# Stops for GpSimd's DMAs, and batches of tiles, in a graph network kernel

## The chip, the cores and the metric

The kernel runs on one core of a Trainium2 chip. A core has five engines that work side by side, each on its own list of instructions: TensorE (PE in the profile; its weight loads are PEld), VectorE (DVE), ScalarE (ACT), GpSimd (POOL) and SyncE (SP). They meet only at semaphores. Data moves by DMA, which any of several engines issues. The metric is the device time of one execution in microseconds (us), lower is better; the time of a kernel is the median of several runs.

## The reference

12,500 nodes with 32 features, 400,000 edges, each with a source, a destination, 16 attributes and a weight. Node features are normalised, go four times through an edge network with a GRU, and then once through a weighted sum over neighbours:

```
h = relu(layernorm(x))
edge_mats = (edge_attr_16 @ W_bond + b_bond).reshape(-1, 32, 32)
for _ in range(4):                                   # STEPS
    msg = einsum('eij,ej->ei', edge_mats, h[dst])
    agg = segment_sum(msg, src, num_segments=12500)
    h = gru_cell(agg, h, W_ih, W_hh, b_ih, b_hh)
x = x + h
h = relu(layernorm(x))
norm = deg_inv_sqrt[src] * edge_weight * deg_inv_sqrt[dst]
x = x + segment_sum(h[src] * norm[:, None], dst, 12500)
```

`deg_inv_sqrt` is 1/sqrt of how many edges end in a node, and 0 where none does. All is float32.

## The kernel before, in words

The 400,000 edges are 3,125 tiles of 128. The kernel has these stages, one after another.

**Sort.** In 125 iterations of 25 tiles, each of five passes of five tiles, the edges are put into the order of their nodes. For each tile TensorE adds up, in `nextf`, how many edges of each key have come so far, and looks the next free place of each edge up in it. So a tile needs the state that the tiles before it left. The five tiles of a pass go in batches, which the table `BATCHES` names: tiles 0 and 1, 2 and 3, and 4. For each batch TensorE waits until ScalarE has copied the state of the batch before (`nfs[k]`, called next_free in the profile, line 709, semaphore `s_nf`), adds the batch's own tiles and reports (`s_add`), and ScalarE copies again. Inside a batch, VectorE makes good for tiles that share keys: its compare on line 827 has a tile against itself and the ones before it in the batch, so a batch of two has one compare of 128x128 and one of 128x256. VectorE then multiplies the looked-up places out (lines 819 and 839), and from them comes the place of each edge. GpSimd scatters the edges to their places in DRAM, one software DMA for a tile of 128 rows of 21 numbers, 25 to an iteration (`scatter`, line 868). Before number 8 and number 16 of them it waits until all that it has issued in this buffer have landed (`s_sc`); the first scatters of an iteration don't wait for those of the iteration before, which has the other buffer.

**Steps.** Each of the four steps goes through 202 blocks of 16 tiles, two blocks (`GI`) to a group. GpSimd gathers the 32 features of each edge's node from DRAM, one software DMA for a tile (line 1121, called h_rows in the profile). VectorE spreads them (`spread_h`, line 1167, h_by_quarter) and masks the edges' attributes (line 1159, a_masked); TensorE makes outer products of the two (line 1307, outer), eight pairs of tiles to a block; ScalarE copies each pair out of PSUM (line 1353, outer_sums); TensorE weighs the sums of the group before in between (line 1275, msg_psum), VectorE scans them (line 1176), TensorE turns them, and they are stored in DRAM. Orders between the engines are written out by hand as semaphores. In GpSimd's loop there are these waits:

- `s_rec`, `s_hb`: the block's edges are loaded, and VectorE has spread the block that had this buffer before (there are four buffers, `RB`);
- `s_t` at tile 0: TensorE has made the outer products of the block two before;
- `s_hg` of the block before, at tile 0: all 16 of its gathers have landed;
- `s_hg` of the block itself, at tile 8 (`HALF`): its first eight have landed.

**Node update.** After the last block of a step, GpSimd gathers the sums of the nodes, 14 groups (`NG`) of seven (`GB`), in one row of 98 software DMAs, `s_g[g]` counting those of a group (line 1131, outer_sums in the profile). VectorE takes each group as it comes (`aggregate`, lines 1232 to 1236), TensorE and ScalarE make the gates (line 1368 is ScalarE's copy of what TensorE turned), VectorE ends the GRU (`update`, lines 1247 to 1252), and SyncE writes the new features. A group can't be updated before the one ahead of it is.

**Messages and node sums.** The last layer: GpSimd scatters 3,232 tiles of weighted rows (line 1607), and TensorE sums them by node.

`hold(engine)` makes an engine finish the waits that stand before it, ahead of what follows.

## Time and profile before

| | us |
|---|---|
| median of 3 runs | 32239.18 |
| lowest and highest | 32210.18, 32266.37 |
| the profiled execution | 32224.82 |
| its span | 32223.3 |
| GpSimd busy | 19241.9 (60%) |
| TensorE busy, matmuls | 18135.7 (56%) |
| VectorE busy | 12345.3 (38%) |
| ScalarE busy | 6407.7 (20%) |

The profile is one execution, taken by the hardware's profiler. The span is the time from its first instruction to its last. An engine's busy time leaves out waits, register instructions and the issue of DMAs by other queues; for GpSimd a software DMA is shown with the time that GpSimd itself spends on it, not with the transfer. No engine is busy all of the time: they take turns in waiting for each other, and what each waits for is in the views of waits and in the brackets of a timeline. "issue" is a wait for nothing that the profile shows, and "remote" one whose releasing semaphore event matches no recorded end of work on this core.

### The profile page before, as it was taken

How to read it: one execution, taken by the hardware profiler on the slowest of the kernel's cores; microseconds unless marked ns; L12 is line 12 of the kernel's file. 1: busy time of each engine (PE TensorE's matmuls, PEld its weight loads, DVE VectorE, ACT ScalarE, POOL GpSimd, SP SyncE). 2: the span in 40 equal slices, each digit the busy share in tenths (PEclk: the TensorE clock that was granted, in tenths of full speed). 3: DMA queues.
4: the chain of work that ended last, by engine and by line, in shares of the span. 5: the costliest groups of instructions: out<-in, count | busy, mean ns of one | idle time of the engine just before them, and what ended most of it. 6: DMA issues, size and time to landing. Idle time of an engine off the chain costs nothing. (4 is left out here: it accounts for less than half of the span.)

```text
span 32223.3 us, 273443 instructions
## 1 busy us (share of the span) xinstructions
PE 18135.7 (56%) x73252; PEld 11508.4 (36%) x73253; DVE 12345.3 (38%) x18995; ACT 6407.7 (20%) x11838; POOL 19241.9 (60%) x19883
## 2 busy tenths in 40 slices
PE   5555555477776667777757777766777772000004
PEld 4333333244444444444434444434444441000003
DVE  7666666433333333333333333333333333111113
ACT  4222222222222112222212222212222221000000
POOL 2555555566666556666656666655666665777772
PEclk5666666688888878888878888878888885555555
DMA  2222222211111111111111111111111111222224
GB/s 92 87 87 87 87 87 87 55 28 29 28 29 28 26 26 28 29 28 29 28 25 28 29 28 29 28 25 27 29 29 28 28 29 36 55 55 55 55 55 124
DMA packets 2423092, 1449.77 MB, mean 45 GB/s; under 512 B 1772222, under 2 KB 2253003, under 8 KB 2404168
## 3 DMA queue, kind: packets, MB, share of 16 engines
q1 hardware_dynamic: 720484, 980.18, 10.2%
q0 software_dynamic: 635936, 335.84, 6.3%
q10 hardware_dynamic: 1066560, 132.51, 2.7%
q8 instruction: 40, 0.66, 0.0%
q14 instruction: 72, 0.58, 0.0%
HBM read 1035.83 MB, written 411.12 MB: 45 GB/s over the span
## 5 line engine op out<-in xcount | busy, mean ns | idle before, releaser
L1121 POOL DMA_INDIRECT h_rows<-h_table,rec x12928 | 12228.4, 946 | 7801.5 <-issue 4831.6
L1307 PE MATMUL outer<-a_masked,h_by_quarter 128*128 128x272 f32 x25856 | 8228.8, 447 | 5938.1 <-DVE h_by_quarter L1167 5938.1
L1307 PEld LDWEIGHTS outer<-a_masked,h_by_quarter 128*128 128x128 f32 x25856 | 5498.7, 219 | 10031.8 <-issue 8919.7
L1275 PE MATMUL msg_psum<-outer_sums,w_bond_blocks 128*128 128x512 f32 x13736 | 7633.3, 645 | 0.0
L1353 ACT COPY outer_sums<-outer 128x544 f32<-128x544 f32 x6464 | 3957.3, 612 | 15701.0 <-PE outer L1307 12080.8
L868 POOL DMA_INDIRECT edges_by_node<-row,place x3125 | 3001.1, 960 | 2593.1 <-DVE row L792 1205.0
L1607 POOL DMA_INDIRECT messages_by_bucket<-ms,ix x3232 | 3423.9, 1059 | 1143.7 <-issue 1119.5
L1159 DVE TENSOR_TENSOR a_masked<-rec,gates 128x4352 f32<-128x4352 f32 x808 | 3781.6, 4680 | 21.8 <-DMA rec<-edges_by_node 21.8
L1167 DVE TENSOR_TENSOR h_by_quarter<-h_rows,gates 128x2048 f32<-128x2048 f32 x808 | 1848.7, 2288 | 4420.4 <-DMA h_rows<-h_table,rec 4289.5
L1275 PEld LDWEIGHTS msg_psum<-outer_sums,w_bond_blocks 128*128 128x128 f32 x13736 | 2889.9, 210 | 881.9 <-issue 221.9
L1176 DVE TENSOR_TENSOR_SCAN scan<-carry_flags,scan,msg_psum 128x512 f32<-128x512 f32 x404 | 517.0, 1280 | 5625.9 <-issue 3446.6
L654 PE MATMUL nextf<-o_hi,o_lo 128*128 128x98 bf16 x3125 | 533.8, 245 | 2306.6 <-ACT next_free L709 1329.1
L661 PE MATMUL plook<-next_free,ot_f 128*128 128x98 f32 x6250 | 1447.4, 369 | 0.5
L1588 PE MATMUL pgb<-ident_f,gsp_by_chunk_of_tile 128*128 128x128 f32 x404 | 109.8, 427 | 2315.1 <-DVE gsp_by_chunk_of_tile L1512 1632.8
L654 PEld LDWEIGHTS nextf<-o_hi,o_lo 128*128 128x128 bf16 x3125 | 335.6, 122 | 2741.0 <-issue 2693.3
L1521 DVE COPY weights_psum<-rec 128x16 f32<-128x16 f32 x202 | 39.1, 194 | 3173.0 <-DMA messages_by_bucket<-ms,ix 2637.6
L661 PEld LDWEIGHTS plook<-next_free,ot_f 128*128 128x128 f32 x6250 | 1212.9, 265 | 29.5 <-issue 1.7
L1582 PE MATMUL pgt<-ident_f,gl 128*128 128x128 f32 x404 | 109.3, 426 | 1939.3 <-DMA gl<-g_by_chunk 1596.6
L1196 DVE TENSOR_TENSOR node_d<-node_d,scan_t_psum 128x98 f32<-128x98 f32 x396 | 102.5, 259 | 2835.7 <-PE scan_t_psum L1284 1616.7
L709 ACT COPY next_free<-nextf 128x98 f32<-128x98 f32 x1875 | 444.7, 237 | 3495.7 <-remote 2475.4
L827 DVE SCALAR_TENSOR_TENSOR junk<-key_row,key_f,constants_psum 128x128 bf16<-128x128 f32 (+1 forms) x3125 | 1049.8, 396 | 2.1 <-issue 2.1
L839 DVE TENSOR_TENSOR slots_times_bucket<-plook,o_hi 128x490 f32<-128x490 f32 x625 | 413.1, 661 | 1475.4 <-remote 1356.4
(273 smaller groups left out, 13113.4 us busy)
## 6 DMA issues: line engine op xcount, KB each, us to landing
h_rows<-h_table,rec POOLq DMA_INDIRECT x12928
key_row<-source_keys SPq DMA_DIRECT2D x125, 1600.0 KB
rec<-edges_by_node SPq DMA_DIRECT2D x1010, 168.0 KB
carry_flags<-carry_flags SPq DMA_DIRECT2D x505, 256.0 KB
chunk_sums<-scan_t ACTq DMA_DIRECT2D x1616, 64.0 KB
low_key_row<-source_low_keys SPq DMA_DIRECT2D x126, 800.0 KB
mr<-messages_by_bucket SPq DMA_DIRECT2D x220, 392.0 KB, 3.0
messages_by_bucket<-zeros SPq DMA_DIRECT2D x125, 689.5 KB
```

The lines of the kernel that those rows point to most:

```text
L654: last = pe.matmul(nextf[:, 0:HB], o_lo[b][:, s * S + j, :], o_hi[b][:, s * S + j, :], start=False, stop=False, skip_group_check=True)
L661: last = pe.matmul(plook[(b + s) % 2][:, j * HB:(j + 1) * HB], ot_f[b][:, s * S + j, :], nfs[k][:], start=True, stop=True, skip_group_chec ...
L827: last = dve.scalar_tensor_tensor(out=junk[j][:, 0:m, :], in0=by_tile[:, u - m + 1:u + 1, :], scalar=key_f[b][:, u:u + 1], in1=pcon[:, 3 - ...
L868: pool.indirect_dma_start(out=r3, out_offset=bass.IndirectOffsetOnAxis(ap=place[b][:, u:u + 1], axis=0), in_=row[b][:, u, :], in_offset=No ...
L1121: pool.indirect_dma_start(out=hb[r][:, u, :], out_offset=None, in_=ht, in_offset=bass.IndirectOffsetOnAxis(ap=rec[r][:, u, W_DST:W_DST + 1 ...
L1159: dve.tensor_tensor(am[j][:], rec[r][:, :, 0:K1].unsqueeze(3).broadcast_to([P, J3, K1, CPT]), mask_ps.unsqueeze(1).unsqueeze(1).broadcast_ ...
L1167: dve.tensor_tensor(hq[j][:], hb[r][:].unsqueeze(2).broadcast_to([P, J3, NQ, D]), quarter_ps.unsqueeze(1).unsqueeze(3).broadcast_to([P, J3 ...
L1176: dve.tensor_tensor_scan(sc[b][:], fl[b][:], pm[:, 0:GW], sc[1 - b][:, GW - 1:GW], ALU.mult, ALU.add).then_inc(s_scan, 1)
L1275: last = pe.matmul(pm[:, 0:GW], wb[:, k, :], ts[b][:, k, :], start=(k == 0), stop=(k == K1 - 1))
L1307: last = pe.matmul(pt[g % RING][:, u, 0:KC], hq[j][:, g * GPB + u, :, :].rearrange("p q d -> p (q d)"), am[j][:, g * GPB + u, :, :].rearra ...
L1353: act.copy(ts[b][:, :, at:at + w].rearrange("p k (u c) -> p u k c", c=CPT), pt[g % RING][:, :, 0:KC].rearrange("p u (k c) -> p u k c", k=K ...
L1607: pool.indirect_dma_start(out=m2_all, out_offset=bass.IndirectOffsetOnAxis(ap=ix[r][:, u:u + 1], axis=0), in_=ms[r][:, u, :], in_offset=No ...
```

## The change

Three places are changed.

- In the sort, `BATCHES` has two entries, tiles 0 to 2 and tiles 3 and 4; the junk tile of VectorE's compares is 128x384. GpSimd's stops in a scatter are before numbers 7, 13 and 19.
- In the steps the gathers of tiles 7 and 15 of each block count on semaphores of their own (`s_hl`), shared by all blocks, and the other 14 on `s_hg`. A stop of GpSimd waits for the 14, or the first seven of them, and for the `s_hl` that isn't the last gather issued. VectorE's `spread_h` waits for all three.
- In the node update GpSimd waits before each group of seven gathers until those of the group before have landed.

```diff
@@ -40,6 +40,7 @@
 J2 = 16
 J3 = 16
 GI = 2
+HALF_OF_TILES = J3 // 2
 TU = 4
 RB = 4
 GB = 7
@@ -533,7 +534,7 @@
                 sb, pb = alloc(c3)
                 S = 5
                 NS = J1 // S
-                BATCHES = ((0, 2), (2, 4), (4, S))
+                BATCHES = ((0, 3), (3, S))
                 NB3 = len(BATCHES)
                 at_ = [sb(f"attr{b}", [P, J1, KA]) for b in range(2)]
                 wt = [sb(f"weight{b}", [P, J1]) for b in range(2)]
@@ -550,7 +551,7 @@
                 o_bd = sb("o_bd", [P, 2 * J1 + S, HB], BF16)
                 neg_part = sb("neg_part", [P, 1])
                 nfs = [sb(f"next_free{k}", [P, HB]) for k in range(NB3)]
-                junk = [sb(f"junk{j}", [P, 2, P], BF16) for j in range(S)]
+                junk = [sb(f"junk{j}", [P, 3, P], BF16) for j in range(S)]
                 prod_b = sb("earlier_times_bucket", [P, S, HB])
                 prod_l = sb("slots_times_bucket", [P, S, HB])
                 rep_ = [sb(f"repetitions{b}", [P, J1]) for b in range(2)]
@@ -862,7 +863,7 @@
                         pool.wait_ge(s_place, it + 3)
                         hold(pool)
                         for u in range(J1):
-                            if u in (8, 16):
+                            if u in (7, 13, 19):
                                 pool.wait_ge(s_sc[b], i * (16 * J1) + 16 * u)
                                 hold(pool)
                             pool.indirect_dma_start(
@@ -992,6 +993,7 @@
 
             s_rec = [sem(f"rec3_loaded{j}") for j in range(RB)]
             s_hg = [sem(f"h_gathered{j}") for j in range(RB)]
+            s_hl = [sem(f"h_gathered_at{u}") for u in (HALF_OF_TILES - 1, J3 - 1)]
             s_fl = [sem(f"carry_flags_loaded{b}") for b in range(2)]
             s_a = sem("a_made")
             s_hb = sem("h_spread")
@@ -1024,7 +1026,8 @@
             GPB = 2
             NB = J3 // GPB
             RING = 2
-            HALF = J3 // 2
+            HALF = HALF_OF_TILES
+            REST_OF = 16 * (J3 - 2)
             KC = K1 * CPT
             with ExitStack() as c7:
                 sb, pb = alloc(c7)
@@ -1113,20 +1116,26 @@
                                         hold(pool)
                                     if u == 0 and (j or past):
                                         other = b * GI if j else (1 - b) * GI + GI - 1
-                                        pool.wait_ge(s_hg[other], (s * USES[b if j else 1 - b] + i) * (16 * J3) + (16 * J3 if j or b else 0))
+                                        pool.wait_ge(s_hg[other], (s * USES[b if j else 1 - b] + i) * REST_OF + (REST_OF if j or b else 0))
+                                        pool.wait_ge(s_hl[0], n0 * 16 + j * 16)
                                         hold(pool)
                                     if u == HALF:
-                                        pool.wait_ge(s_hg[r], (s * USES[b] + i) * (16 * J3) + 16 * u)
+                                        pool.wait_ge(s_hg[r], (s * USES[b] + i) * REST_OF + REST_OF // 2)
+                                        if j or past:
+                                            pool.wait_ge(s_hl[1], n0 * 16 + j * 16)
                                         hold(pool)
                                     pool.indirect_dma_start(
                                         out=hb[r][:, u, :], out_offset=None, in_=ht,
                                         in_offset=bass.IndirectOffsetOnAxis(ap=rec[r][:, u, W_DST:W_DST + 1].bitcast(I32), axis=0)
-                                    ).then_inc(s_hg[r], 16)
+                                    ).then_inc(s_hl[u // HALF] if u % HALF == HALF - 1 else s_hg[r], 16)
                         groups_of_step(pool, s, group)
                         for b in range(2):
                             pool.wait_ge(s_st[b], s * (16 * TU * USES[b]) + 16 * TU * USES[b])
                         hold(pool)
                         for g in range(NG):
+                            if g:
+                                pool.wait_ge(s_g[g - 1], s * (16 * GB) + 16 * GB)
+                                hold(pool)
                             for h in range(g * GB, (g + 1) * GB):
                                 pool.indirect_dma_start(
                                     out=sums[:, h, :], out_offset=None, in_=st,
@@ -1162,7 +1171,9 @@
 
                         def spread_h(n, b, i, j):
                             r = b * GI + j
-                            dve.wait_ge(s_hg[r], (s * USES[b] + i) * (16 * J3) + 16 * J3)
+                            dve.wait_ge(s_hg[r], (s * USES[b] + i) * REST_OF + REST_OF)
+                            for landed in s_hl:
+                                dve.wait_ge(landed, n * 16 + 16)
                             dve.wait_ge(s_t, n * NB + NB)
                             dve.tensor_tensor(hq[j][:], hb[r][:].unsqueeze(2).broadcast_to([P, J3, NQ, D]),
                                               quarter_ps.unsqueeze(1).unsqueeze(3).broadcast_to([P, J3, NQ, D]),
```

How the instructions stand in the program of each engine. First GpSimd, in the loop over the blocks of a step, the first block of a round: before,

```order
L1116 ISA [waits outer_in_psum]
L1121 DMA h_rows0<-h_table,rec3_0 128x32 [waits h_gathered3]
L1121 DMA h_rows0<-h_table,rec3_0 128x32 x7
L1119 ISA
L1121 DMA h_rows0<-h_table,rec3_0 128x32 [waits h_gathered0]
L1121 DMA h_rows0<-h_table,rec3_0 128x32 x7
```

and now (h_gathered_at7 and h_gathered_at15 are `s_hl`):

```order
L1119 ISA [waits outer_in_psum]
L1120 REGISTER_ALU [waits h_gathered3]
L1127 DMA h_rows0<-h_table,rec3_0 128x32 [waits h_gathered_at7]
L1127 DMA h_rows0<-h_table,rec3_0 128x32 x7
L1123 ISA
L1127 DMA h_rows0<-h_table,rec3_0 128x32 [waits h_gathered0,h_gathered_at15]
L1127 DMA h_rows0<-h_table,rec3_0 128x32 x7
```

The gathers keep their number and order. The stop between two rows of eight asks, before, for the semaphore of all the gathers so far; now for that of 14, or seven, and for the shared one that the last gather but eight raised, so that the last one issued is not among them.

GpSimd in the sort, one iteration with the second buffer: before,

```order
L868 DMA edges_by_node<-row1,place1 413696x21 [waits rows_made,places_made]
L868 DMA edges_by_node<-row1,place1 413696x21 x7
L868 DMA edges_by_node<-row1,place1 413696x21 [waits rows_scattered1]
L868 DMA edges_by_node<-row1,place1 413696x21 x7
L868 DMA edges_by_node<-row1,place1 413696x21 [waits rows_scattered1]
L868 DMA edges_by_node<-row1,place1 413696x21 x8
```

and now:

```order
L869 DMA edges_by_node<-row1,place1 413696x21 [waits rows_made,places_made]
L869 DMA edges_by_node<-row1,place1 413696x21 x6
L869 DMA edges_by_node<-row1,place1 413696x21 [waits rows_scattered1]
L869 DMA edges_by_node<-row1,place1 413696x21 x5
L869 DMA edges_by_node<-row1,place1 413696x21 [waits rows_scattered1]
L869 DMA edges_by_node<-row1,place1 413696x21 x5
L869 DMA edges_by_node<-row1,place1 413696x21 [waits rows_scattered1]
L869 DMA edges_by_node<-row1,place1 413696x21 x5
```

Of 25 scatters, where there were rows of 8, 8 and 9, there are rows of 7, 6, 6 and 6.

ScalarE in the sort, one pass: before (the copies next_free, then the one-hot tiles of the next iteration),

```order
L709 COPY next_free0<-nextf 128x98 [waits tiles_added]
L709 COPY next_free1<-nextf 128x98 [waits tiles_added]
L709 COPY next_free2<-nextf 128x98 [waits tiles_added]
L680 ACTIVATE distance3_1<-low_key_row1,neg_part 128x640 [waits distances_from_low_keys]
L682 ACTIVATE ot_f1<-distance3_1,ones_f 128x640 [waits distances_from_low_keys]
L709 COPY next_free0<-nextf 128x98 [waits tiles_added]
```

and now:

```order
L710 COPY next_free0<-nextf 128x98 [waits tiles_added]
L710 COPY next_free1<-nextf 128x98 [waits tiles_added]
L681 ACTIVATE distance3_1<-low_key_row1,neg_part 128x640 [waits distances_from_low_keys]
L683 ACTIVATE ot_f1<-distance3_1,ones_f 128x640 [waits distances_from_low_keys]
L710 COPY next_free0<-nextf 128x98 [waits tiles_added]
```

One of three copies of the state is gone, and with it one wait of ScalarE for TensorE (tiles_added) and one of TensorE for ScalarE in each pass.

## Rows read from the trace of the kernel before

**Rows 1.** Two stages: us, busy PE, PEld, DVE, ACT, POOL, clock, DMA share, GB/s.

```profile
430.00:6160.00 5730.00, 2864.00 (x13207) 1824.69 (x13204) 3596.72 (x11891) 1542.78 (x4016) 3079.77 (x3198) 0.64 0.27 85
6160.00:11150.00 4990.00, 3503.10 (x10998) 2164.88 (x10998) 1759.54 (x1014) 1033.54 (x1707) 3083.76 (x3260) 0.84 0.15 28
```

**Rows 2.** The waits of the steps, 6160 to 26800 us: us in total, times, longest.

```profile
ACT outer_sums L1353 <- PE outer L1307: 12080.8, 4479, 32.5
...
PE outer L1307 <- DVE h_by_quarter L1167: 5938.1, 808, 192.5
...
DVE h_by_quarter L1167 <- DMA h_rows<-h_table,rec: 4289.5, 715, 19.5
...
POOL h_rows L1121 <- DMA h_rows<-h_table,rec: 2966.9, 1201, 5.9
```

**Rows 3.** The gathers of the first step: shortest/median/longest in ns, first and last start.

```profile
L1121 POOL DMA_INDIRECT h_rows<-h_table,rec x3232: 942/947/978, 6207.2 to 11145.7; - x191
```

**Rows 4.** The timeline of GpSimd in a block: start, duration, [idle before <-releaser].

```profile
15038.75 0.95 POOL L1121 DMA_INDIRECT h_rows<-h_table,rec  x1 [0.31 <-issue]
15040.02 0.95 POOL L1121 DMA_INDIRECT h_rows<-h_table,rec  x1 [0.32 <-issue]
15043.24 0.94 POOL L1121 DMA_INDIRECT h_rows<-h_table,rec  x1 [2.27 <-issue]
```

**Rows 5.** The timeline of VectorE in the same block.

```profile
15039.47 1.28 DVE L1176 TENSOR_TENSOR_SCAN scan<-carry_flags,scan,msg_psum 128x512 f32<-128x512 f32 x1 [13.88 <-PE msg_psum L1275]
15042.49 2.29 DVE L1167 TENSOR_TENSOR h_by_quarter<-h_rows,gates 128x2048 f32<-128x2048 f32 x1 [1.61 <-issue]
```

**Rows 6.** One instruction of each pass of the sort, line 819.

```profile
L819 DVE TENSOR_TENSOR earlier_times_bucket<-nextb,o_bd x625: 656/659/671, 469.7 to 6038.6; 128x490 f32<-128x490 f32 x157
```

**Rows 7.** The waits of the sort, 430 to 6160 us.

```profile
ACT next_free L709 <- remote: 2475.4, 488, 25.0
DVE slots_times_bucket L839 <- remote: 1356.4, 178, 24.6
...
DVE earlier_times_bucket L819 <- remote: 406.2, 115, 13.3
```

**Rows 8.** The timeline of ScalarE in the sort.

```profile
3000.89 0.24 ACT L709 COPY next_free<-nextf 128x98 f32<-128x98 f32 x1 [11.03 <-remote]
...
3005.18 0.24 ACT L709 COPY next_free<-nextf 128x98 f32<-128x98 f32 x1 [4.04 <-remote]
```

**Rows 9.** The timeline of GpSimd in the sort.

```profile
2997.54 0.96 POOL L868 DMA_INDIRECT edges_by_node<-row,place  x1 [0.30 <-issue]
3000.48 0.96 POOL L868 DMA_INDIRECT edges_by_node<-row,place  x1 [1.98 <-DMA edges_by_node<-row,place]
```

**Rows 10.** The gathers of one node update, line 1131.

```profile
L1131 POOL DMA_INDIRECT outer_sums<-chunk_sums,last_chunk x98: 943/947/1127, 11192.8 to 11315.7; - x98
```

**Rows 11.** The timeline of VectorE in the same node update.

```profile
11320.35 0.39 DVE L1247 TENSOR_TENSOR h_by_quarter<-h_by_quarter,gates 128x224 f32<-128x224 f32 x1 [53.31 <-ACT h_by_quarter L1368]
...
11387.29 0.39 DVE L1232 TENSOR_TENSOR agg_h_one<-outer_sums,has_edges 128x224 f32<-128x224 f32 x1
...
11399.19 0.39 DVE L1252 TENSOR_TENSOR agg_h_one<-h_by_quarter 128x224 f32<-128x224 f32 x1
```

**Rows 12.** Groups of instructions of the messages stage: busy, mean ns | idle before, releasers.

```profile
L1607 POOL DMA_INDIRECT messages_by_bucket<-ms,ix x3232 | 3423.9, 1059 | 1143.7 <-issue 1119.5 <-DVE ms L1525 23.8 <-DVE ms L1536 0.3
...
L1553 ACT COPY gc<-pgb 128x512 f32<-128x512 f32 x101 | 59.2, 586 | 786.8 <-PE pgb L1588 426.3 <-issue 360.5
```

**Rows 13.** The timeline of TensorE, first and last outer products of one block.

```profile
15021.23 2.18 PE L1307 MATMUL outer<-a_masked,h_by_quarter 128*128 128x272 f32 x4 [7.29 <-DVE h_by_quarter L1167]
...
15036.36 1.08 PE L1307 MATMUL outer<-a_masked,h_by_quarter 128*128 128x272 f32 x4
```

**Rows 14.** Groups of VectorE's line 827 in the sort by shape: busy, mean ns | idle.

```profile
L827 DVE SCALAR_TENSOR_TENSOR junk<-key_row,key_f,constants_psum 128x128 bf16<-128x128 f32 x1875 | 640.5, 342 | 2.1 <-issue 2.1
L827 DVE SCALAR_TENSOR_TENSOR junk<-key_row,key_f,constants_psum 128x256 bf16<-128x256 f32 x1250 | 595.5, 476 | 0.0
```

## The prediction

> **What bounds the kernel now.** I read the span by stage first [rows 1]: 5,730 us of sorting, then four steps, the first of which runs to 11150 us; messages and a rest follow. The change touches the sort, the steps, and the node update between two steps.
>
> In the steps the waits say who is late [rows 2]. TensorE waits 5938.1 us in all, each time for VectorE's h_by_quarter, and VectorE waits 4289.5 us for the gather DMA. So the gathers, which GpSimd issues one by one, set the pace. A block is 16 of them; 3232 from 6207.2 to 11145.7 us [rows 3] are 202 blocks of 24.45 us. Of this one gather after another costs 1.25 us (15038.75 to 15040.02 [rows 4]): 16 x 1.25 = 20.0. The rest, 4.4, is the two stops, where GpSimd waits until all gathers have landed: there the next one starts 3.22 us after the last (15040.02 to 15043.24) instead of 1.25. VectorE, which waits for the same landing, starts at 15042.49 [rows 5], so a gather lands about 2.4 us after its start and GpSimd needs 0.8 more to start the next.
>
> In the sort a batch of tiles goes from TensorE to ScalarE and back, three times in each of 625 passes. A pass takes 8.91 us (469.7 to 6038.6 [rows 6]), an iteration (five passes) 44.6. VectorE is busy 3596.7 us in the stage [rows 1], 28.8 an iteration, and would be the bound. But ScalarE's copy L709 waits 2475.4 us and VectorE 1356.4 + 406.2 us [rows 7] for something that is marked "remote": the semaphore of TensorE rises long after the matmul is recorded. Two such copies in a row idle 11.03 and 4.04 us [rows 8] while GpSimd issues scatters; the first ends at 3000.89, just when GpSimd's stop does, at 3000.48 [rows 9]. The node update shows the same without a sort: GpSimd issues 98 gathers in a row (11192.8 to 11315.7 [rows 10]); VectorE idles 53.31 us for a copy that waits for TensorE, and is released at 11320.35 [rows 11], when the gathers are over. The other groups pass in the 79 us after that, to 11399.6.
>
> In the steps, where GpSimd stops after 8, no wait on TensorE is marked "remote" among the first by size [rows 2]; nor in the messages, where GpSimd issues 3232 scatters without any stop for a landing and ScalarE's copy of TensorE's result waits for nothing remote [rows 12]. So a long run of GpSimd's DMAs is needed for the late reports, but isn't enough.
>
> **The change part by part.** I make the sum against the profiled execution, 32224.8 us (span 32223.3); the median of the three timed runs, 32239.2, is 0.04% more.
>
> *Stops of the steps.* Each now waits for all gathers but the last. That one was issued 1.25 us earlier, so each of 2 x 808 stops ends 1.25 earlier: at most 2,015 us with the first of each step left out. What opposes it: one more wait instruction or two on GpSimd (each below the 0.32 that GpSimd idles between two gathers [rows 4], which holds all that the next issue needs; I put 0.08 on each stop, 130 us), and the next thing that is late. TensorE's block runs from 15021.23 to 15037.44, 16.2 us [rows 13]. It begins 2.53 after VectorE's spread does, and the spread 2.47 after the last gather: the block ends 21.2 us after its last gather. GpSimd may start block n+2 only when TensorE has ended block n. Now that start comes at 1.95 + 19.45 + 1.95 = 23.3 after the last gather of n (two stops at 1.95 between starts, 15 gathers with one such stop), 0.8 of it behind the wait: 1.3 us of slack, where today there are 5. In every other block VectorE's scan stands before the spread: it starts 2.0 after TensorE's last outer (15039.47), and the spread could start 1.8 later, so 3.8 after TensorE's last outer, 25.0 after the last gather of n. The landing would allow it at 1.95 + 19.45 + 2.47 = 23.9. It is 1.1 late, which leaves 0.2 of the 1.3. I charge 0.2 us a block (160). TensorE's own chain over two blocks, 16.2 + 16.2 + 3.8 + 2.5 = 38.7, is 19.4 a block and doesn't bind. GpSimd's block becomes 22.3, the sum of this part -2015 + 130 + 160 = -1,725. Bounds: -2,100 (the DMA delays in the mean stop shrink too) and, if only half the stop's gain comes, -900. VectorE's two extra waits per spread stand where it idles 6.0 us on the mean (4289.5 / 715 [rows 2]).
>
> *Sums group by group.* 13 more stops an update. A group takes 6 x 1.25 + 3.2 = 10.7; the last gather starts 13 x 10.7 + 7.5, and 0.8 for the waits' own time, after 11192.8, at 11340.2, lands at 11342.6, and its group needs what the last one does today, 11387.29 to 11399.6, 12.3 us [rows 11]. The update ends at 11354.9 instead of 11399.6: -45, four times -180, if stops free TensorE's reports as stops after 8 do in the steps. If they don't, nothing is gained, and nothing lost up to +45 each. The trace has the idle of 53.31 us that ends with the gathers. A rule speaks against reading it so: the Trainium skill, "SBUF — State Buffer", section "Who interferes with whom", says "PE and ACT never wait on anyone". By it the stops here and in the sort are pure cost; the trace differs from it as far as it goes, since the groups pass as soon as the gathers are over.
>
> *Sort.* Three batches become two: a third fewer trips TensorE, ScalarE, TensorE. VectorE compares one tile against three now: 342 and 476 ns for one and two [rows 14] make 610 for three, +0.27 a pass, +1.35 an iteration. GpSimd's scatter of 25 gets a third stop: 25 x 1.26 + 2 x 1.68 = 35 becomes 36.7 (0.96 + 0.30 a scatter, 2.94 between starts at a stop [rows 9]). The longest run without a stop, over the seam of two scatters, falls from 9 + 8 to 6 + 7. VectorE loses (1356.4 + 406.2) / 125 = 14.1 us an iteration to late reports. With 2/3 of the trips: 9.4; with the run as 13/17 as well: 7.2. Saved 4.7 to 6.9, less 1.35: 3.4 to 5.5, I take 4.4, x 125 = -550. The floor is GpSimd's own 36.7 an iteration: (44.6 - 36.7) x 125 = -990. The other end: nothing freed, VectorE's and GpSimd's additions on the path, 3.05 x 125 = +380.
>
> Sum: 32224.8 - 1725 - 180 - 550 = 29,770.
>
> **The rivals.**
> *The steps bind elsewhere.* The slack of 0.2 us in every other block is thin, and landings vary. If TensorE or the scan takes a further 1.2 us a block: +1,000, 30,750. For it: the numbers above; against: the chain of 19.4.
>
> *Late reports are not GpSimd's doing.* Then sort and sums gain nothing and VectorE's 1.35 x 125 is paid: 32224.8 - 1725 + 170 = 30,670. Against it: the idle that ends with the gathers. The rule quoted above from "SBUF — State Buffer" of the Trainium skill gives this time.
>
> *Slower: the steps get late reports too.* Today every stop lets GpSimd's DMAs run dry. With one always in flight they never do, and the run, as far as TensorE is concerned, may be endless, as in the node update. A late report costs 2475.4 / 488 = 5.1 us. One in each half block makes TensorE's block 16.2 + 10.2 and its chain 29.6 instead of 24.4: +4,150, less 730 of the other parts, 35,600. It decides from 5 us a block on (19.4 to 24.4); with one report per block the whole is about 31,500, still faster. For it: 98 gathers with some 0.32 idle between are enough for 53 us. Against: idle of 1.0 us remains at each stop, the messages with no stop at all show nothing, and TensorE has far less to do there.
>
> *It doesn't leave one in flight.* Each stop's count names 7 or 14 gathers of the shared semaphore and the one at place 7 or 15 by its own, so it does; I give this no chance.
>
> **How the numbers follow.** Forecast 57%, 29,770, own range 29,200 to 30,350. Steps bind elsewhere 14%, reports not GpSimd's 8%, one late report per block 5%: all faster. Late reports in the steps 14%, slower. 2% for no change within 0.2% (64 us, about what a measurement of this kernel tells from none). That makes faster 0.84, same 0.02, slower 0.14. The range of 29,150 to 31,600 leaves out the slower case and a little below. For the median of timed runs I add nothing that matters: 29,770.
>
> **What would show it.** At a stop of the steps the next gather starts 1.9 to 2.0 us after the last, and "DMA h_rows" falls from 2966.9 us to under 900; 202 blocks take 4,500 us, not 4,938. Waits of GpSimd on "PE outer", 0 today, appear but small. In the node update no idle of VectorE over 10 us, and 98 gathers over 147 us. In the sort "remote" of L709 under 1,700 us and a pass of 8.0. I am wrong if ScalarE's outer_sums copy waits "remote" in the steps, or the gather pitch of 1.25 itself grows, for the 1.25 carries the whole sum.

## The result and the profile after

The changed kernel takes 32,982 us against 32,215 us before: 1.0228 times as long (95% interval 1.0204 to 1.0252). 29,770 us was forecast. The profiled execution has a span of 32,960.0 us, 736.7 more than before (32,223.3). By where the gathers of the four steps begin and end in the two traces it splits in four; the last line is what is left behind the last of these gathers:

| | before | after | difference | forecast |
|---|---|---|---|---|
| start of the first step's gathers | 6207.2 | 5731.5 | -476 | -550 |
| four rows of 3232 gathers | 24.43 us a block | 26.16 us a block | +1,392 | -1,725 |
| three times the time between two steps' gathers | 261.2 | 217.1 | -132 | -135 |
| the rest, with the fourth node update | | | -48 | -45 |

So the node updates came as forecast, the sort nearly, and the steps went the other way. What took them is what the prediction has as its slower rival: late reports. A report is the rise of a semaphore by which TensorE tells another engine that a matmul has ended.

The stages of the profile after (us; busy time and count of PE, PEld, DVE, ACT, POOL; clock, DMA share, GB/s), to be held beside [rows 1]:

```profile
430.00:5700.00 5270.00, 2625.22 (x13205) 1736.19 (x13202) 3750.97 (x11898) 1370.49 (x3391) 3091.68 (x3210) 0.69 0.29 93
5700.00:11050.00 5350.00, 3554.17 (x11012) 2168.45 (x11013) 1751.66 (x1006) 1026.85 (x1709) 3072.39 (x3248) 0.82 0.14 26
```

The engines do the same work in a step as before (TensorE 3,554 us against 3,503, GpSimd 3,072 against 3,084), but from its first gather to its last it takes 369 us longer (5307.8 against 4938.5). TensorE's clock hardly moved (0.82, was 0.84). The loss is waiting. The waits of the steps, from 6,160 to 27,600 us:

```profile
ACT outer_sums L1364 <- PE outer L1318: 8506.8, 3995, 33.3
ACT outer_sums L1364 <- remote: 5161.5, 992, 14.1
...
DVE scan L1187 <- remote: 4589.7, 268, 22.1
...
POOL h_rows L1127 <- PE outer L1318: 3054.0, 241, 18.5
PE outer L1318 <- DVE h_by_quarter L1178: 3039.1, 378, 34.4
...
DVE h_by_quarter L1178 <- DMA h_rows<-h_table,rec: 955.2, 182, 18.0
...
POOL h_rows L1127 <- DMA h_rows<-h_table,rec: 716.5, 587, 4.3
```

Against [rows 2]: GpSimd's wait for its own gathers fell from 2966.9 to 716.5 us, VectorE's from 4289.5 to 955.2. That part of the change does what it says. But "remote" waits, of which the kernel before had none in the blocks of the steps, are there with 5161.5 us on ScalarE's copy and 4589.7 on VectorE's scan, both of which wait for TensorE; and GpSimd, which had never waited long for TensorE's outer products, does so for 3054.0 us.

Where GpSimd's time goes shows in the mean distance from one gather's start to the next, over the 32 gathers of a group. All others are 1.25 us in both kernels, but for the second gather of a block, 1.47 before and 1.25 after:

| us over the stop at | before | after |
|---|---|---|
| tile 8, first block | 3.13 | 1.91 |
| tile 0, second block | 3.98 | 3.23 |
| tile 8, second block | 3.18 | 1.99 |
| tile 0, first block | 3.14 | 10.26 |

With the two second gathers the stops gave back 3.6 us a group. The stop ahead of each group, where GpSimd now waits for TensorE's outer products, took 7.1.

One block shows what holds TensorE up (start, duration, [idle before <-releaser]). GpSimd, the last two gathers of one block and the first of the next:

```profile
15018.35 0.95 POOL L1127 DMA_INDIRECT h_rows<-h_table,rec  x1 [0.30 <-issue]
15019.61 0.95 POOL L1127 DMA_INDIRECT h_rows<-h_table,rec  x1 [0.31 <-issue]
15023.81 0.94 POOL L1127 DMA_INDIRECT h_rows<-h_table,rec  x1 [3.25 <-issue]
```

TensorE's last outer products and weighed sums in it:

```profile
15017.76 1.18 PE L1318 MATMUL outer<-a_masked,h_by_quarter 128*128 128x272 f32 x4 [0.45 <-ACT outer_sums L1364]
15018.78 1.88 PE L1286 MATMUL msg_psum<-outer_sums,w_bond_blocks 128*128 128x512 f32 x4
15026.95 0.82 PE L1318 MATMUL outer<-a_masked,h_by_quarter 128*128 128x272 f32 x1 [6.29 <-DVE h_by_quarter L1178]
```

ScalarE and VectorE, which wait for these:

```profile
15022.75 1.13 ACT L1364 COPY outer_sums<-outer 128x544 f32<-128x544 f32 x2 [5.04 <-remote]
```

```profile
15023.09 1.28 DVE L1187 TENSOR_TENSOR_SCAN scan<-carry_flags,scan,msg_psum 128x512 f32<-128x512 f32 x1 [17.46 <-remote]
```

The last outer product ends at 15018.94. ScalarE copies it at 15022.75, 3.8 us later. (The profile models the ends of matmuls; but TensorE had begun its next matmuls at 15018.78, so it wasn't held up itself.) The scan starts 4.2 us after the same outer product; before it was 2.0 (15037.44 to 15039.47 [rows 5, 13]). Both are let go within 0.4 us of each other, some 2 us after GpSimd is done with its last gather (15020.56). Then the spread, TensorE's next block, and GpSimd's next gathers, which wait for TensorE, are all late.

In the node update the 98 gathers have their stops:

```profile
L1140 POOL DMA_INDIRECT outer_sums<-chunk_sums,last_chunk x98: 942/947/997, 11086.0 to 11232.7; - x98
```

146.7 us instead of 122.9 [rows 10], and VectorE ends the last group 15 us later, with no idle of over 8 us from the first group on:

```profile
11247.22 0.39 DVE L1263 TENSOR_TENSOR agg_h_one<-h_by_quarter 128x224 f32<-128x224 f32 x1
```

In the sort (stretch from 430 to 5,600 us) the "remote" waits are all but gone, 113.3 us on ScalarE's copy where [rows 7] have 2475.4, and a pass takes (5554.0 - 469.6) / 624 = 8.15 us instead of 8.92 [rows 6]:

```profile
ACT next_free L710 <- remote: 113.3, 46, 30.7
```

```profile
L820 DVE TENSOR_TENSOR earlier_times_bucket<-nextb,o_bd x625: 656/658/670, 469.6 to 5554.0; 128x490 f32<-128x490 f32 x157
```

### The profile page after: what moved, and what is told of

The parts are those of the page before. It is cut to its first block and busy times, and to the rows that moved or that the text cites. A ratio compares the mean times of both kernels' runs of the same rounds, so it can differ in the third digit from the quotient of the medians.

```text
span 32960.0 us, 272808 instructions
## 1 busy us (share of the span) xinstructions
PE 18094.6 (55%) x73252; PEld 11418.1 (35%) x73253; DVE 12473.9 (38%) x18995; ACT 6209.1 (19%) x11213; POOL 19244.2 (58%) x19883
## 5 line engine op out<-in xcount | busy, mean ns | idle before, releaser
L643 PE MATMUL nextb<-o_bd,rest_b 128*128 128x490 bf16 x624 | 297.9, 477 | 2377.1 <-DVE earlier_times_bucket L820 2067.5
L662 PE MATMUL plook<-next_free,ot_f 128*128 128x98 f32 x6250 | 1222.5, 345 | 0.0
L828 DVE SCALAR_TENSOR_TENSOR junk<-key_row,key_f,constants_psum 128x128 bf16<-128x128 f32 (+2 forms) x3125 | 1216.2, 449 | 3.2 <-DMA key_row<-source_keys 3.2
L662 PEld LDWEIGHTS plook<-next_free,ot_f 128*128 128x128 f32 x6250 | 1092.6, 253 | 0.3
L645 PE MATMUL nextb<-o_bd,ones_b 128*128 128x490 bf16 x2496 | 963.1, 529 | 0.0
L710 ACT COPY next_free<-nextf 128x98 f32<-128x98 f32 x1250 | 290.0, 232 | 3210.1 <-PE nextf L655 1600.6
```

What stands on the lines that cost most here:

```text
L645: pe.matmul(nextb[:, 0:SW], ones_b[:], dst_tiles(was + r, S), start=False, stop=False, skip_group_check=True)
L662: last = pe.matmul(plook[(b + s) % 2][:, j * HB:(j + 1) * HB], ot_f[b][:, s * S + j, :], nfs[k][:], start=True, stop=True, skip_group_chec ...
L828: last = dve.scalar_tensor_tensor(out=junk[j][:, 0:m, :], in0=by_tile[:, u - m + 1:u + 1, :], scalar=key_f[b][:, u:u + 1], in1=pcon[:, 3 - ...
```

## The experiments

Medians in us; "before" is the kernel before, run on the same chip beside it. It took 32,212 in the first four experiments, 31,773 in the next four, 31,691 in the four after those and 32,235 in the last four, so a difference is taken inside such a set of four, except where the text says so.

**1. The change without its part in the steps.** The stops, semaphores and VectorE's wait of the steps as before:

```diff
-  pool.wait_ge(s_hg[other], (...) * REST_OF + (REST_OF if j or b else 0))
-  pool.wait_ge(s_hl[0], n0 * 16 + j * 16)
+  pool.wait_ge(s_hg[other], (...) * (16 * J3) + (16 * J3 if j or b else 0))
...
```

> The change without its part in the steps (stops of the steps wait for all gathers, as before; sort and sums as changed). Theory A, late reports: all of the loss is TensorE's reports coming late in the steps since GpSimd's DMAs no longer pause there, and the three parts add up. By the two traces the sort is 475 us shorter and the four node updates 183, so this is 32223 - 475 - 183 = 31,565 us, the block of the steps 24.4 us as before, and no wait 'remote' of ScalarE's outer_sums copy. Theory B, the parts depend on each other (the steps lose by what the sort or the update left behind): the steps stay above 24.8 us a block and the time is above 31,900.

31,487 (before 32,212; ratio 0.9772, 0.9755 to 0.9788). Block 24.34 us. The sort and sums alone make the kernel faster, by 726 us; the whole loss comes with the stops of the steps, and no wait on TensorE is "remote" there any more:

```profile
ACT outer_sums L1357 <- PE outer L1311: 11972.4, 4492, 34.5
...
PE outer L1311 <- DVE h_by_quarter L1171: 5568.0, 795, 35.6
...
POOL h_rows L1122 <- DMA h_rows<-h_table,rec: 2737.0, 1119, 5.8
```

**2. The new semaphores, but every gather awaited.**

```diff
   pool.wait_ge(s_hl[0], n0 * 16 + j * 16)
+  pool.wait_ge(s_hl[1], n0 * 16 + j * 16)          # at tile 0
...
+  pool.wait_ge(s_hl[0], n0 * 16 + j * 16 + 16)     # at tile 8
```

(The two comments are not in the kernel.)

> The changed kernel with its three semaphores and longer lists of waits, but each stop of the steps also waits for the last gather issued, so that none is in flight. Theory A (it is the gather left in flight, or the shorter pause that comes with it): like the kernel without the part in the steps, 31,565 to 31,700 us, no 'remote' waits in the steps. Rival C (the shared semaphores, or the two waits more of VectorE and one or two more of GpSimd, are what costs): as slow as the changed kernel, 32,900 us.

31,904 (before 32,212), outside both ranges. No "remote" waits in the steps; block 24.9 us. Theory A holds for the larger part: 1,080 us of the difference to the changed kernel (32,982, taken beside a kernel before of 32,215) go with the last gather or the short pause. But 417 us over experiment 1 come with the semaphores themselves, or with the one wait more that each stop has here; so far rival C is right. The gathers' distance over the stop at the middle of a group is 4.69 us on average, where experiment 1 has 3.92, and at the end of a group 3.89 against 3.13. The second gather of a block comes 0.22 us sooner, and the other two stops are the same, 3.13, though they too have more waits than before. What lengthens these two I did not settle.

**3 and 5. The change, with memsets of GpSimd behind each stop.** First 13 one-column memsets, then 40:

```diff
+  pool.wait_ge(s_pause[0], n0 + j)
+  hold(pool)
+  for c in range(PAUSES):
+      last = pool.memset(pause[0][:, c:c + 1], 0.0)
+  last.then_inc(s_pause[0], 1)
...
```

> The changed kernel, and behind each stop of the steps, which still waits for all but the last gather, 13 one-column memsets of GpSimd, about 1.3 us. So GpSimd is not idle longer, but issues no DMA for about 3.3 us, and the last gather lands meanwhile. If a pause in issuing DMAs is what frees TensorE's reports: block of 24.5 us, 31,550 to 31,750 us, few 'remote' waits. If GpSimd has to sit idle in a wait, or has to wait for the landing itself: the late reports stay and the time is 33,000 or more (27 us a block).

32,065 (before 32,212). The test was not what it was meant to be: the memsets made the stop only 0.43 us longer (2.34 us from start to start at tile 8), not 1.3. Block 25.2 us, "remote" waits of ScalarE 3323.5 us against 5161.5. So a stop longer by 0.43 us gave a block shorter by 1.0, but neither theory's number.

> As the kernel with 13 memsets behind each stop, but with 40. The 13 lengthened the distance of two gathers over a stop only from 1.91 to 2.34 us (0.033 us each), so 40 should make it 3.2 us, what a stop for all gathers takes. GpSimd still waits for all but the last gather and is busy with memsets in the rest. If a pause in issuing DMAs is what frees TensorE's reports: no 'remote' wait of ScalarE's outer_sums copy worth naming, block 24.9 us as in the kernel that waits for all gathers with the same semaphores, 31,850 to 32,000 us. If GpSimd has to sit idle in the wait for the landing: 'remote' waits of 3,000 us and more stay, and the time is 32,600 or more.

32,100 (before 31,773 on this chip), 100 over the range of the first theory and 500 below the second's. Block 25.0 us, and the gathers' distance at tile 8 is 3.45 us. Of the "remote" waits in the steps (6,000 to 26,000 us; 5161.5 us in the changed kernel) next to nothing is left:

```profile
ACT outer_sums L1380 <- PE outer L1334: 10428.9, 4069, 34.9
...
DVE h_by_quarter L1194 <- DMA h_rows<-h_table,rec: 4395.6, 689, 19.4
...
ACT outer_sums L1380 <- remote: 77.2, 34, 3.2
```

GpSimd never waited for its last gather; it only issued no DMA for 3.45 us from the start of one gather to the next, and spent the added time on memsets. That is enough to free TensorE's reports. Whether it is the pause in issuing or that the last gather lands in it can't be told apart here, since a gather lands 2.4 us after its start.

**4. Three stops for all gathers in 32, not four.** Sort and sums as changed, the steps on the old semaphores:

```diff
-  if u == HALF:
+  if (j, u) == (1, 6):
+      pool.wait_ge(s_hg[b * GI], (s * USES[b] + i) * (16 * J3) + 16 * J3)
+  if (j, u) in ((0, 11), (1, 6)):
       pool.wait_ge(s_hg[r], (s * USES[b] + i) * (16 * J3) + 16 * u)
```

and at tile 0 only the first block of a group waits for the one before it.

> Sort and sums as changed; in the steps stops wait for all gathers, but there are three in 32 gathers (after 11, 22 and 32) instead of four, so runs of 10 and 11 without a stop. Theory A with a threshold (in the trace of the changed kernel reports are late from the tenth gather in a row on, and hardly below): one stop of 1.9 us less in two blocks, 404 x 1.9 = 768 us off 31,565, less some late reports: 30,800 to 31,200 us. If any lengthening of the runs brings late reports in proportion: no gain, 31,500 to 32,200. Rival D (the steps are bound by TensorE and VectorE already at less than 24.4): no gain without any 'remote' wait.

30,755 (before 32,212; ratio 0.9549, 0.9533 to 0.9565), with its repeat (15) the fastest of all, 732 us below experiment 1. Block 23.45 us. Late reports are here, too: 2344.9 us "remote" on ScalarE's copy, not one of them over 7.4 us, where the changed kernel has 5161.5. VectorE's waits ahead of node_d, for TensorE too, are "remote" as well. All of it cost less than the stop saved. Of the 768 us that a stop less was to give, 732 came:

```profile
DVE node_d L1200 <- remote: 4072.0, 354, 13.8
...
ACT outer_sums L1357 <- remote: 2344.9, 671, 7.4
```

**6. One stop for all gathers in 16.**

```diff
-  if u == HALF:
-      pool.wait_ge(s_hg[r], (s * USES[b] + i) * (16 * J3) + 16 * u)
-      hold(pool)
```

> Sort and sums as changed; in the steps GpSimd stops once in 16 gathers, for all of them. Two stops of 1.9 us fewer than in the kernel with the old stops would give 31,487 - 808 x 1.9 = 29,950 us without late reports. Theory A with the threshold of about ten: runs of 16 have late reports behind the tenth gather, as in the changed kernel, and the time is 31,500 to 33,000. Rival (only the gather in flight at the stop matters, not the length of the run): 29,950 to 30,300 us and no 'remote' waits.

33,218 (before 31,773; ratio 1.046), 218 over theory A's range and far from the rival's. Block 26.5 us, with no gather ever in flight over a stop, and more "remote" waits than in the changed kernel:

```profile
ACT outer_sums L1353 <- remote: 6629.2, 1318, 14.3
DVE scan L1176 <- remote: 6152.1, 314, 21.8
...
POOL h_rows L1118 <- PE outer L1307: 3525.3, 375, 16.6
```

So a long enough run is enough by itself, and the gather in flight does harm by making one run out of two.

The table counts this from the traces of the steps. Each pair of outer products is taken with its own copy by ScalarE, if ScalarE was idle when the pair's last matmul ended. The rows say how many gathers GpSimd had issued by then since its last pause (2.3 us or more from start to start), the numbers how many of the copies began over 1.5 us after the matmul's end:

| gathers since a pause | before | changed | exp. 4 | exp. 5 | exp. 6 |
|---|---|---|---|---|---|
| up to 6 | 0% | 1% | 1% | 0% | 0% |
| 7 and 8 | 0% | 1% | 23% | 3% | 14% |
| 9 and 10 | none | 8% | 50% | none | 73% |
| 11 and 12 | none | 63% | 31% | none | 89% |
| 13 to 16 | none | 91% | none | none | 1 of 11 |
| over 16 | none | 58% | none | none | none |
| in a pause | 0% | 1% | 5% | 0% | 0% |

(In experiment 6 few copies count behind the twelfth gather, since ScalarE is then still behind with the ones before.) In the changed kernel the late reports begin two gathers later than in experiment 6, so its stop of 1.9 us at tile 8 is not quite nothing. And the length of the run isn't all. Counted in the same way, the sort of the kernel before has 50% of the copies of the state late at five and six scatters since a pause, and 98% at seven and eight; the changed sort has none of 122 late at 11 and 12. Nor does a late report always wait for a pause: of the 1,012 late "remote" copies in the changed kernel's steps, 613 begin in one, and 366 while the gathers go on.

**7 and 8. The sort's batches alone, and its stops alone,** on the kernel before: `BATCHES = ((0, 3), (3, S))`, or `if u in (7, 13, 19)`.

> The kernel before with the two batches of the sort alone. In the trace of the change the sort is 475 to 525 us shorter. Theory A (late reports depend on the length of GpSimd's runs): the trips saved give some 100 to 300 us, 31,910 to 32,110 us, and many of the 'remote' waits stay. Rival (the number of trips is all): -475 or more, 31,740 us.

> The kernel before with GpSimd's stops in the sort before numbers 7, 13 and 19 alone. Theory A: the 'remote' waits of the sort nearly go, and the time falls by 200 to 400 us, 31,810 to 32,010 us. Rival (trips are all; a third stop only costs GpSimd 1.7 us an iteration): 32,212 to 32,420 us.

32,132 and 31,703, with before at 31,773 (ratios 1.0132, 1.0107 to 1.0157, and 0.9977, 0.9967 to 0.9986). The batches alone cost 360 us, with long "remote" waits, the stops alone gain 70 us. For the batches both theories are wrong, in the direction too: fewer trips were to save time. For the stops theory A has the direction, but not the amount. All amounts had been worked out where the kernel before takes 440 us more, and no trace of it was taken on this chip, so why the batches cost time stays open. In experiment 7 the waits of the sort read (first stretch to 6,100 us)

```profile
ACT next_free L709 <- remote: 2601.2, 434, 35.6
DVE slots_times_bucket L839 <- remote: 1216.4, 207, 21.0
```

and with the stops alone

```profile
ACT next_free L709 <- remote: 1215.6, 339, 27.1
...
DVE slots_times_bucket L839 <- remote: 342.1, 93, 19.7
```

**9. The kernel before once more.**

> The kernel before once more, for its trace on the chip of this call. Between two chips its median differed by 440 us (32,212 and 31,773), while steps and updates took the same in all traces. Theory: the difference lies in the sort alone, where the 'remote' waits of ScalarE and VectorE are smaller on the faster chip. If the time here is near 31,773, the sort's last scatter starts near 5,660 us instead of 6,118 and the 'remote' waits sum to some 3,400 us or less instead of 4,240; near 32,212 they are as in the first trace. Rival: the difference is in the steps (gather landings), a block of 23.9 us instead of 24.4.

31,659, with a block of 24.37 us and the sort's last scatter at 5588.2 us: of the 566 us between the two traces of this kernel 530 lie ahead of the first gather, and 55 in the rows of gathers. ScalarE's "remote" waits are as before, though (2276.2 us; [rows 7] 2475.4), and the three sum to 3,065 us where [rows 7] have 4,238; 974 of the 1,173 us are VectorE's:

```profile
ACT next_free L709 <- remote: 2276.2, 452, 15.2
...
DVE earlier_times_bucket L819 <- remote: 410.4, 148, 14.7
DVE slots_times_bucket L839 <- remote: 378.4, 122, 20.4
```

**10. The stops of the steps alone,** on the kernel before.

> The kernel before with the stops of the steps alone as changed. By the traces the steps cost 808 x 1.7 = 1,400 us more and nothing else changes: before + 1,400 to 1,500 us, a ratio of 1.043 to 1.047. Rival (part of the loss comes with the new sort or sums): under + 1,200 us.

34,337 (before 31,691; ratio 1.0816): +2,645, nearly twice what was expected, blocks of 27.8 us. At nine and ten gathers since a pause 30% of the copies are late here, where the changed kernel has 8%.

**11. The sort as changed, batches and stops,** on the kernel before.

> The kernel before with the sort as changed, batches and stops, and nothing else. Its sort ends at 5,625 to 5,643 us in all traces so far. So the time is 31,670 us on any chip (31,487 of the kernel with old stops in the steps, plus 183 for the sums): 540 us below before where before takes 32,212, 100 us where it takes 31,773. Rival (the gain is a fixed 500 us): before - 500 on any chip.

31,736 (before 31,691; ratio 1.0006, 0.9992 to 1.0021). The time is 66 us from where it was expected on any chip, and the gain is none on this one. The new sort takes nearly the same everywhere: in all its traces the first gather of the steps starts between 5684 and 5732 us. With the old one it starts at 6207 and 6218 us on two chips and at 5667 and 5677 in two traces of this one.

**12. Experiment 4 without the sums' waits for the group before.**

> The kernel with three stops in 32 gathers, without the wait for the group before in the sums' gathers, so with 98 gathers in a row in each node update. Theory A: TensorE's reports in the node update come late again, each update takes 45 us longer: 30,755 + 183 = 30,940 us. Rival (the waits do nothing, the shorter update has another cause): 30,755 us or less.

31,499 (before 31,691), 559 over what was expected. The time between two steps' gathers is 263.8 us, where experiment 4, on another chip, has 216.6: 47 us each, as expected, and idles of VectorE like that of [rows 11] are back:

```profile
10710.08 0.39 DVE L1248 TENSOR_TENSOR h_by_quarter<-h_by_quarter,gates 128x224 f32<-128x224 f32 x1 [53.37 <-issue]
```

The rest is a block of 24.1 us instead of 23.45. It was not expected. It stands on the chip on which experiment 10's block, too, was longer than elsewhere.

**13 to 16. The change, the stops of the steps alone, experiment 4 and experiment 1, all on one chip.**

> The whole change, once more, on one chip with the three others of this call. If the size of the late reports depends on the chip and the parts add up: this is the change without its part in the steps plus what the stops of the steps alone add to before, within 150 us. If the parts depend on each other: the block of the steps is 26.2 us here and 27.8 us with the stops alone on the same chip, some 1,300 us apart.

> The stops of the steps alone, on one chip with the whole change. Chip: block within 0.3 us of that of the whole change. Parts: 27.8 us against 26.2.

> Three stops in 32 gathers. On the first chip 730 us below the change without its part in the steps. If late reports are larger on this chip the gain is less: a block between 23.4 and 24.2 us, 30,750 to 31,350 us; still below the kernel with the old stops.

> The change without its part in the steps. No late reports in it, so 31,490 us on any chip, as before, within 50 us, whatever the kernel before takes here.

With before at 32,235: the change 32,919 (1.0223), the stops alone 33,656 (1.0425), experiment 4 30,753 (0.9538, 0.9522 to 0.9554), experiment 1 31,550 (0.9779). The parts add up: 31,550 plus the 1,421 of the stops alone is 32,971, 52 us from the whole. The block is 26.1 us in both kernels with the new stops. Experiment 4's kernel takes the same as on its first chip (30,755), and experiment 1's 63 us more, 10 more than was allowed for. So it is not the parts that made experiment 10 worse, but the chip, or something else that differs between two sets of runs. By the trace of experiment 14 the old sort takes 500 us more than the new one on this chip. The chip with the quick old sort (experiments 9 to 12) is the one on which the steps lose most, so it isn't simply a chip with fewer late reports.

## Why the prediction was wrong

- *What bounds the steps: right.* GpSimd's stops were on the path, and three stops instead of four took 732 us off, 0.9 us a block for half a stop each (experiment 4).
- *The stops of the steps: wrong.* This is the step that failed: "GpSimd's block becomes 22.3, the sum of this part ... = -1,725". At tile 8 the stops did end 1.2 us earlier: 1.91 us from start to start, where 1.95 was taken. But the overlap with TensorE was put at a slack of 0.2 to 1.3 us a block, as if its reports stayed prompt, and they didn't. A stop of 1.9 us is hardly a pause for them: 16 gathers and more became the run, and most reports behind the tenth came late. So at the first gather of a group GpSimd waits for TensorE, 10.26 us from start to start where 1.95 was taken. +1,392 us came of it, where -1,725 were forecast. The term of 130 us for the added waits was too small as well: experiment 2 has 417 for them, with one wait more at each stop.
- *The rival "the steps get late reports too": right in kind and place, too large in price.* It put TensorE's chain, 19.4 us a block, at 29.6 with two late reports of 5.1 us in each, and said that it decides from 5 us a block on. The block is 26.2, 6.8 more than the chain, and in experiment 10 27.8, 8.4 more. The evidence to give it more than 14% stood in the text: late reports in the sort with a stop at least every eight or nine scatters, and the change made the run of the steps 16. The argument against it, that 1.0 us of idle remains at each stop, had no row behind it that such an idle frees a report.
- *Sums: right.* 44 us an update, 45 were forecast, and experiment 12 takes them back.
- *Sort: near on the chip that was forecast; its mechanism is in part not shown.* -476 where -550 was forecast, and the "remote" waits went, as it said. But the size is that of a chip: some 500 on a second (experiments 14 and 16), 0 on a third (experiment 11). The sum also counts a third fewer trips as a gain, and on a fourth chip they cost 360 us without the new stops. That the sum came near owes something to luck.
- *The rule on who waits for whom: the use made of it failed.* By it stops were to be pure cost. But what waits for TensorE is held up, by 5161.5 us on ScalarE alone, and on one chip this comes and goes with GpSimd's stops (experiments 1, 2, 5 and 6). The rule, from "SBUF — State Buffer" of the Trainium skill, section "Who interferes with whom", speaks of the ports, and says nothing of the reports; as a rule on ports no run here speaks against it.

What makes a report late isn't settled: only that late reports came with long runs of GpSimd's DMAs, and that pauses of 3.1 us and more after every eighth gather kept them out of the steps.

## What to carry to other kernels

A wait can do a second job besides the one it was written for. Here GpSimd's stops for its gathers also let TensorE's semaphores through, and a stop shortened by 1.2 us did its own job better and the other one no longer. Before a stop is made shorter, make the runs between full stops a little longer (here 11 instead of 8) and look at the waits marked "remote". That gained 2.3% here over the same kernel with its old stops (experiment 4), where one stop in 16 made it 4.6% slower than the kernel before (experiment 6). Take the length from a run of the stage itself: in this kernel's sort half of the reports were late already at the fifth and sixth scatter.

## What the hardware showed that was not expected

- Reports of TensorE's matmuls come late, and let ScalarE wait up to 14 us, when GpSimd issues software DMAs 1.25 us apart without a pause. In the steps of experiment 6 14% were over 1.5 us late at seven and eight gathers since a pause of 2.3 us, and 73% at nine and ten; with runs of 8 and pauses of 3.1 us (the kernel before), none of 6,464, and 4 of 6,461 in experiment 9. In the sort of the kernel before it was 50% at five and six.
- The kernel before differs by 1.7% between four chips (31,691 to 32,235 us), by the trace of experiment 9 mostly in the sort, where reports are late all along. The stops of the steps alone lose 1,421 us on one chip and 2,645 on another, which is the one with the quick sort. A kernel with few late reports differs by 63 us between two chips (31,487 and 31,550). Each chip was measured in one set of runs, so chip and set can't be told apart.
- 13 memsets of one column made a stop of GpSimd just 0.43 us longer.
